# Handing the last sequence's rows over from SBUF, issuing the first expert weights from ScalarE, and writing "variance plus epsilon" in another form

**Trace summary.** How to read it: one execution, slowest core, us unless ns; L and a number is a source line. 1 busy time by engine, 2 the same in 40 slices (tenths; PEclk the granted TensorE clock), 3 DMA queues, 4 the chain that set the end, 5 groups by cost and what they waited for, 6 DMA issues and landing times. The chain is left out here.

```text
span 830.5 us, 12200 instructions
## 1 busy us (share of the span) xinstructions
PE 626.5 (75%) x2800; PEld 373.2 (45%) x2800; DVE 693.6 (84%) x1388; ACT 426.8 (51%) x903; POOL 625.6 (75%) x430
## 2 busy tenths in 40 slices
PE   2588788788788787797797768758998984299970
PEld 1233233433433432432442423337777774288870
DVE  4498999999999999999999999936888887167774
ACT  1658357367357357357357344315545440167761
POOL 2759899699699699699699699811667667148887
PEclk9978899899999899899899879879999995599995
DMA  6334434344344344434344433032122331676740
GB/s 180 122 116 158 153 141 155 116 150 155 116 150 155 122 143 155 130 136 155 136 129 155 142 123 128 11 69 62 58 79 64 115 100 45 200 235 213 240 140 25
DMA packets 60005, 107.44 MB, mean 129 GB/s; under 512 B 12760, under 2 KB 34470, under 8 KB 59954
## 3 DMA queue, kind: packets, MB, share of 16 engines
q1 hardware_dynamic: 56274, 99.83, 37.2%
q0 software_dynamic: 2784, 6.37, 2.2%
q10 hardware_dynamic: 896, 0.66, 0.2%
HBM read 82.86 MB, written 11.57 MB: 114 GB/s over the span
## 5 line engine op out<-in xcount | busy, mean ns | idle before, releaser
L361 POOL TENSOR_TENSOR hc<-hb,cR 128x1024 f32<-128x1024 f32 x127 | 297.7, 2358 | 54.6 <-DVE hb L677 49.8
L798 PE MATMUL pY<-hc,ident 128*128 128x512 f32 x508 | 257.1, 643 | 52.6 <-POOL hc L361 43.7
L477 ACT ACTIVATE pA<-delta,aneg 128x512 f32 (+1 forms) x256 | 174.2, 690 | 170.7 <-DVE hb L677 159.5
L798 PEld LDWEIGHTS pY<-hc,ident 128*128 128x128 f32 x508 | 98.8, 202 | 202.3 <-issue 120.0
L677 DVE TENSOR_TENSOR_SCAN hb<-pA,bt 128x512 f32<-128x512 f32 x144 | 167.3, 1203 | 0.4
L677 DVE TENSOR_TENSOR_SCAN hb<-pA,btp 128x512 f32<-128x512 f32 x112 | 135.6, 1210 | 10.3 <-ACT pA L477 9.2
L354 POOL TENSOR_TENSOR btp<-dtu,bR 128x1024 f32<-128x1024 f32 x56 | 132.2, 2361 | 5.7 <-ACT dtu L443 5.7
L665 DVE TENSOR_TENSOR bt<-pU,bR 128x1024 f32<-128x1024 f32 x72 | 86.3, 1199 | 1.2 <-ACT dtu L443 1.2
L755 PE MATMUL pre<-xnT,wtap 128*128 (+1 forms) x128 | 63.9, 649 | 3.2 <-DVE delta L606 2.1
L1280 ACT ACTIVATE a_pr<-a_pS,a_nmx 128x128 f32<-128x128 f32 x128 | 34.8, 383 | 34.3 <-DVE a_nmx L1370 34.3
L602 DVE SCALAR_TENSOR_TENSOR pre<-sq,pre 128x1024 f32<-128x1024 f32 x32 | 39.1, 1223 | 11.7 <-ACT sq L462 11.1
(11 more groups left out here) (215 smaller groups left out, 1070.1 us busy)
## 6 DMA issues: line engine op xcount, KB each, us to landing
bR<-bc_rows SPq DMA_DIRECT2D x64, 512.0 KB, 4.7
cR<-bc_rows SPq DMA_DIRECT2D x64, 512.0 KB, 3.9
m_w1s<-w1x SPq DMA_DIRECT2D x39, 322.0 KB, 3.1
m_rows<-ysort SPq DMA_DIRECT2D x39, 130.0 KB
a_xg<-x_grouped SPq DMA_DIRECT2D x16, 128.0 KB, 2.1
w1x<-in_L_ffn_W SPq DMA_DIRECT2D x8, 256.0 KB, 3.3
w<-in_L_ffn_W SPq DMA_DIRECT2D x8, 256.0 KB, 3.8
x_grouped<-xall SPq DMA_DIRECT2D x60, 32.0 KB, 1.9
```

The lines of the kernel that those rows point to most:

```text
L361: nc.gpsimd.tensor_tensor(hc[:, n % HCB], hb[:, n % 4], cR[:, n // 2 % RQ, n % 2].unsqueeze(1).to_broadcast([P, H, L]), ALU.mult).then_inc ...
L477: nc.scalar.activation(pA[:, h], at(delta, i, off=h * L), ACT.Exp, scale=aneg[:, h, n:n + 1]).then_inc(s_a, 1)
L798: mm = nc.tensor.matmul(pY[:, h], ident[:], hc[:, n % HCB, h], start=(n == 0), stop=(n == N - 1))
```

**Starting point.**

| What | Value |
|---|---|
| Runs before | 832.1, 834.2, 832.86 us |
| The profiled execution's own time | 832.23 us |
| Span of its trace | 830.5 us, 12,200 instructions |
| Busy: PE, DVE, ACT, POOL | 626.5, 693.6, 426.8, 625.6 us (75, 84, 51, 75%) |
| 416 to 478 us (one sequence in the loop) | DVE 59.66, POOL 54.52, ACT 35.59 us busy of 62 |
| 478 to 540 us (the last sequence) | DVE 60.32, POOL 57.50, ACT 24.95 us busy of 62 |
| 540 to 553 us (hand-over to attention) | DVE 4.47, PE 5.08, ACT 0.92, POOL 1.64 us busy of 13 |
| 553 to 715 us (attention, routing) | PE 128.22, DVE 120.02, POOL 89.74, ACT 68.04 us busy of 162 |
| 715 to 830 us (experts) | PE 80.70, POOL 76.48, DVE 71.07, ACT 65.44 us busy of 115 |

**Computes.**

```python
# 1. per sequence: layernorm, W_in, 4-tap convolution, silu, selective scan with 16 states, gate, W_out
def step(h, inp):
    dt_t, u_t, B_t, C_t = inp
    A_bar = jnp.exp(dt_t[..., None] * A)
    h = A_bar * h + dt_t[..., None] * B_t[:, None, :] * u_t[..., None]
    return (h, jnp.sum(h * C_t[:, None, :], axis=-1))
x = _layernorm(x + (x + y @ W_out))
# 2. x is read as (S=8 sequences, B=512, D=128); attention along S, four heads
y = _layer_norm(x + _mha(x, Wqkv, bqkv, Wo, bo), g1, be1)
# 3. top-1 routing to one of 8 experts by argmax(y @ Wg)
for e in range(E):
    m = (idx == e)[:, None]
    out = out + m * (relu(xf @ W1[e] + b1[e]) @ W2[e] + b2[e])
z = _layer_norm(y + out, g2, be2)
return _layernorm(x + z)
```

**Change tried.**

1. `x1` no longer lies in `xall` but in two slots of the attention's buffer `xg`. For the last sequence, four small SBUF to SBUF copies put the 16 rows of each of the first four groups in place; the other 112 rows of these groups are loaded from HBM once the stores of the sequence before are complete. The eight stores of the last sequence move into the attention block, ahead of the bias and weight loads on the sync queue, and the loads of the third group on wait for them.
2. The first four `w1s` loads, with the register loads of the expert numbers, move from the sync queue to ScalarE's, behind its padding writes.
3. "Variance plus epsilon" and the copy of the mean, in the first block, are written as `scalar_tensor_tensor` with a `max` of the same value in place of `tensor_scalar` and `tensor_copy`.
4. The constant row `cst` is made ahead of the last normalisation on VectorE, and ScalarE's copy of it ahead of that engine's DMA issues.

```diff
-        x1 = xall[:, 0:T]
+        x1 = aw["x1"]          # = aw["xg"][:, 2:4]
+        def last_rows(eng, k):
+            eng.wait_ge(s_x1, (NS - 1) * T + 1)
+            for g in range(2):
+                r = (2 * k + g) * TT
+                eng.dma_start(aw["xg"][P - TT:P, k, g], x1[r:r + TT, 0]).then_inc(aw["s_xg"][k], 16)
 # sync queue, end of the first block
-                store_x1(NS - 1)
-            sp.wait_ge(s_x1d, 16 * GT * NS)
+            sp.wait_ge(s_x1d, 16 * GT * (NS - 1))
             for k in range(2):
-                sp.dma_start(aw["xg"][:, k], x1_d[bass.ds(2 * k, 2)].rearrange("g p d -> p g d"))...
+                sp.dma_start(aw["xg"][0:P - TT, k], x1_d[bass.ds(2 * k, 2), 0:P - TT].rearrange("g p d -> p g d"))...
+            last_rows(sp, 0)
 # ScalarE, end of the first block
-            act.wait_ge(s_x1, NS * T)
-            for g in range(1, GT, 2):
-                nc.scalar.dma_start(x1_g[:, g, ...], x1[g * TT:(g + 1) * TT]).then_inc(s_x1d, 16)
             act.wait_ge(aw["s_cp"], 2)
             nc.scalar.copy(aw["cstb"][:], pA[:, 1, 256:256 + DM]).then_inc(aw["s_cc"], 1)
+            last_rows(act, 1)
 # VectorE, first block: token_stats, token_stats_out
-                nc.vector.tensor_copy(mean[:, bass.ds(s * T, T)], mv[:, :, 0])
-                nc.vector.tensor_scalar(ve[:, bass.ds(s * T, T)], mv[:, :, 1], EPS, None, ALU.add)
+                nc.vector.scalar_tensor_tensor(mean[...], mv[:, :, 0], 1.0, mv[:, :, 0], ALU.mult, ALU.max)
+                nc.vector.scalar_tensor_tensor(ve[...], mv[:, :, 1], EPS, mv[:, :, 1], ALU.add, ALU.max)
-                nc.vector.tensor_scalar(ve2[:], mv2[:, :, 1], EPS, None, ALU.add).then_inc(s_ve2, 1)
+                nc.vector.scalar_tensor_tensor(ve2[:], mv2[:, :, 1], EPS, mv2[:, :, 1], ALU.add, ALU.max).then_inc(s_ve2, 1)
-            last_normalise()
             dve.wait_ge(aw["s_cp"], 1)
             nc.vector.tensor_tensor(aw["cst"][:], pA[0:1, 1, 128:128 + DM], aw["bor"][:], ALU.add).then_inc(aw["s_cc"], 1)
+            last_normalise()
 # sync queue, attention block
+            for g in range(P // TT):
+                sp.dma_start(x1_d...[:, g, P - TT:P, :], aw["x1"][g * TT:(g + 1) * TT]).then_inc(aw["s_x1d"], 16)
             ... bias columns, expert_weights(0) ...
+            sp.wait_ge(aw["s_x1d"], 16 * (P // TT) * S)
+            for k in range(2):
+                sp.wait_ge(s_xg[k], 48)
             ...
-            sp.wait_ge(s_eid, 1)
-            es = shared["two_pairs"](eid_i, 0, mybir.EngineType.SP, E - 1)
-            sp.wait_ge(s_ew, 16 * shared["NEW"])
-            for m in range(2):
-                shared["load_w1"](sp, m, es[2 * m:2 * m + 2])
 # ScalarE, end of the attention block, behind its zero_padding
+            act.wait_ge(s_eid, 1)
+            es = shared["two_pairs"](eid_i, 0, mybir.EngineType.Activation, E - 1)
+            act.wait_ge(s_ew, 16 * shared["NEW"])
+            for m in range(2):
+                shared["load_w1"](act, m, es[2 * m:2 * m + 2])
```

More of the change, by code:

```diff
@@ L134, in build_mamba @@
         ident2 = sb("ident2", [P, P])
-        x1 = xall[:, 0:T]
+        x1 = aw["x1"]
+        s_x1d = aw["s_x1d"]
         pU = ps("pU", [P, H, L])
@@ L195, in build_mamba @@
         s_x1 = sem("x1_ready")
-        s_x1d = sem("x1_stored")
         VEC_B = [n for n in range(N) if n not in POOL_B]
@@ L277, in store_x1 @@
                 sp.wait_ge(s_x1, (s + 1) * T)
-                for g in range(0, GT, 2 if s == NS - 1 else 1):
+                for g in range(GT):
                     sp.dma_start(x1_g[:, g, bass.ds(s * TT, TT), :].rearrange("t p d -> p t d"),
@@ L301, in _ @@
                     body(i, i == 0, i == NS - 1)
-                store_x1(NS - 1)
-            sp.wait_ge(s_x1d, 16 * GT * NS)
+            sp.wait_ge(s_x1d, 16 * GT * (NS - 1))
             for k in range(2):
-                sp.dma_start(aw["xg"][:, k], x1_d[bass.ds(2 * k, 2)].rearrange("g p d -> p g d")).then_inc(aw["s_xg"][k], 16)
+                sp.dma_start(aw["xg"][0:P - TT, k], x1_d[bass.ds(2 * k, 2), 0:P - TT].rearrange("g p d -> p g d")).then_inc(aw["s_xg"][k], 16)
+            last_rows(sp, 0)
         NWL = 11
@@ L534, in _ @@
             nc.scalar.copy(aw["wgT"][:], pA[:, 1, 0:aw["E"]]).then_inc(aw["s_wc"], 1)
-            act.wait_ge(s_x1, NS * T)
-            for g in range(1, GT, 2):
-                nc.scalar.dma_start(x1_g[:, g, bass.ds((NS - 1) * TT, TT), :].rearrange("t p d -> p t d"),
-                                    x1[g * TT:(g + 1) * TT]).then_inc(s_x1d, 16)
             act.wait_ge(aw["s_cp"], 2)
             nc.scalar.copy(aw["cstb"][:], pA[:, 1, 256:256 + DM]).then_inc(aw["s_cc"], 1)
+            last_rows(act, 1)
         @block.vector
@@ L555, in token_stats @@
                 dve.wait_ge(s_mv, T * s + T)
-                nc.vector.tensor_copy(mean[:, bass.ds(s * T, T)], mv[:, :, 0]).then_inc(s_mean, 1)
-                nc.vector.tensor_scalar(ve[:, bass.ds(s * T, T)], mv[:, :, 1], EPS, None, ALU.add).then_inc(s_ve, 1)
+                nc.vector.scalar_tensor_tensor(mean[:, bass.ds(s * T, T)], mv[:, :, 0], 1.0, mv[:, :, 0], ALU.mult, ALU.max).then_inc(s_mean, 1)
+                nc.vector.scalar_tensor_tensor(ve[:, bass.ds(s * T, T)], mv[:, :, 1], EPS, mv[:, :, 1], ALU.add, ALU.max).then_inc(s_ve, 1)
             dve.wait_ge(s_x[0], 16)
@@ L930, in attention_weights @@
         "s_cc": sem("a_const_ready"),
+        "s_x1d": sem("x1_stored"),
         "s_xg": [sem("a_x_loaded0"), sem("a_x_loaded1")],
@@ L973, in vector_constants @@
             nc.vector.tensor_scalar(aw["mask"][:, g], mk_i[:], 0.0, -BIG, ALU.is_gt, ALU.mult).then_inc(s_const, 1)
+    assert L // P * DM == 2 * 2 * DM
+    aw["x1"] = aw["xg"][:, 2:4].rearrange("p k g d -> p (k g) d")
     aw["pool"], aw["vector"] = pool_constants, vector_constants
@@ L1151, in x_loaded @@
         def x_loaded(i, k, q):
-            return 16 * (2 * q + k // 2) + 16
+            return 16 * (2 * q + k // 2) + 48
         def scattered(q):
@@ L1178, in expert_weights @@
                                  W2[es].rearrange("e (b p) d -> p e b d", p=P)).then_inc(s_ew, 16)
+            for g in range(P // TT):
+                sp.dma_start(x1_d.rearrange("(t g) p d -> t g p d", g=P // TT)[:, g, P - TT:P, :].rearrange("t p d -> p t d"),
+                             aw["x1"][g * TT:(g + 1) * TT]).then_inc(aw["s_x1d"], 16)
             with nc.allow_non_contiguous_dma(reason="columns of biases"):
```

**Forecast.** The prediction took VectorE in the loop, the chain into the attention and the sync queue before the experts as bounds; 5.5 + 2.5 + 3.5 + 3.6 = 15.1 us less gave 817.8 us, range 812.5 to 823.5.

**After the run.** Run time went down by 0.95%.

The changed kernel takes 825.03 us, the median of 4 runs (823.82 to 826.8), against 833.07 us, now of 4 runs, for the kernel before: a ratio of 0.9905, 95% interval 0.988 to 0.9929. That is 8.0 us less, where 15.1 had been forecast; 825.03 lies above the stated range. The profiled execution took 823.82 us, its trace spans 822.1 us.

What follows compares the result with a forecast made beforehand.

Steps and rivals of the forecast that it cites:

- its three places: VectorE in the sequence loop, last normalisation to the attention's first transpose, and the sync queue between routing and experts.
- the epsilon form: VectorE's epsilon add: no more waiting for GpSimd, 5.5 us over six sequences and 2.5 us in the last.
- the hand-over of the last rows: Last normalisation to attention: direct copies issued about 546.6 let the first transpose start near 549.4, not 552.93: 3.5 us.
- the move of the first expert weights: Routing to experts: four weight loads and register loads run beside the rows on ScalarE's queue: 3.6 us.
- The prediction's other way to a slower kernel: Sequence loop: GpSimd sets the pace, shorter adds become waits; with the stores' delay near 836 us, chance of slower 0.03.
- The strongest way to the other side: Attention: eight stores before the third group's load cost more than gained; with GpSimd pacing near 836 us, chance of slower 0.03.

**Why the prediction held at two of its three places and failed at the first.**

The forecast was 817.8 us, a gain of 15.1; the measured time is 825.03 us, a gain of 8.0. Of the forecast, 8.0 us were to come from the epsilon form, 3.5 from the hand-over of the last rows and 3.6 from the move of the first expert weights. The first brought nothing; the other two together brought 8.0 where they had been priced at 7.1.

**The step that failed: "the scalar_tensor_tensor of the same size took 0.13 us every time", so the new form would free VectorE from waiting for GpSimd.** It had been priced at 8 us: 5.5 inside the loop and 2.5 in the last sequence. It brought nothing. With the new form as the only change the kernel took 833.04 us, ratio 1.0002 (0.9992 to 1.0012), and its adds still had a median of 1.06 us and a longest of 6.52. That the old form waits for GpSimd was read rightly; that the new one would not was read from an instruction that never met a busy GpSimd. The short ones, which make the shift of the mean, ran while GpSimd was idle: in the kernel before, the last began at 533.58 us, GpSimd's product had ended at 532.78 and the next began at 533.79. The same instruction took 4.59 us in the kernel that makes the add with a reduction, where it fell behind the start of a GpSimd product.

The instruction's form decides whether it waits, not its place: at the same place beside GpSimd's products the old `tensor_scalar` and the new `scalar_tensor_tensor` waited alike, and a `tensor_reduce` did not. The new form names the same value as two SBUF inputs, and other rows fit this reason. The last product of `hb` and `cR`, 128x512 and both in SBUF, took 1.28 us in the kernel before, where it began 0.73 us before the end of a GpSimd product, and 0.74 us in the kernel with the reduction, where it began 0.18 us before that end. The gate instruction of z, also a scalar_tensor_tensor, on 128x512 but with one input in PSUM, took 0.66 to 0.68 us all sixteen times in the kernels before and after, and 0.69 us wholly inside a GpSimd product in the kernel with the reduction. But one SBUF input isn't a safe sign: the old `tensor_scalar` had only one and took 6.44 us, while the aggregates of the statistics, which have one too, took 0.38 us for four inside a GpSimd product. The Trainium skill (SBUF — State Buffer, Who interferes with whom) says that a VectorE instruction with two SBUF inputs contends with a GpSimd instruction that reads SBUF, and names `tensor_scalar` and `copy` among those that can take the shared port pair by their performance mode. By these sentences the new form must wait and the old one can; the longest adds of either form, 6.69 and 6.44 us, agree. No run separates the number of inputs or the mode from the rest of the form, so this reason is argued, not shown.

**That the term existed is shown, and it was somewhat oversized.** With the same add as a `tensor_reduce` over the variance and a constant beside it, one SBUF input, all eight took 0.161 us and the kernel 818.72 us, 6.3 us below the changed one. The prediction's other way to a slower kernel had been that GpSimd paces the loop, so that shorter adds only turn into waits; that didn't happen either. The loop gave 5.0 us over six sequences where 5.5 had been put down. The last sequence gave 1.3 us where it had been 2.5: there the shift instruction took 4.59 us in its turn, and GpSimd sat idle for 1.88 us behind it, as long as it had behind the add (1.89). That this alone accounts for the difference is read from the order of the rows, not tested. The same Trainium skill section says that `tensor_reduce` never contends on this chip; the 0.161 us agree.

**The hand-over was read rightly and priced at 3.5 us, a little low.** From the last gate product to the first transpose of the attention it is 13.3 us before and 9.4 after, so 4.0 less: the trip to HBM and back is replaced by copies issued at 545.32 us, 2.4 us ahead of the transpose. They are issued 6.9 us after the last gate product, where 7.0 had been forecast. With everything but the move of the weights the kernel took 828.09 us, 4.9 less than before (interval 2.7 to 6.2), which includes the earlier order of the constant row. The strongest way to the other side had been that the eight stores, now ahead of the third group's load on the sync queue, hold the attention up. That didn't happen: from the attention's first transpose to the expert numbers it took 156.1 us after and 156.3 before.

**The move of the first expert weights was priced a little high, at 3.6 us.** Its loads and register loads no longer stand ahead of the rows on the sync queue. Alone it brought 3.0 us (829.95 against 832.96; ratio 0.9965, 0.9954 to 0.9976). The rows are issued 3.3 us sooner after the expert numbers, 4.9 in place of 8.2. Of this 1.3 us are given back, while weights and rows are in flight together with the DMA share at 1.00; the forecast had put nothing down for that. 1.1 us come back in the rest of the expert block: 0.5 of them between the first transpose and the first product with the weights (1.6 us before, 1.1 after), as TensorE no longer waits 0.43 us in between for the second pair of rows; the cause of the others wasn't tested.

**The main cause of the measured outcome** is thus the sum of two moves: the weights (3.0 us alone) and the hand-over with the order of the constant row (4.9 us in the medians), together 7.9 of the 8.0 us, and an epsilon form that is worth 0.0. What stays open is how the 4.9 us divide between the copies and the constant row, and the 0.9 us between 4.9 and the 4.0 of the traces: the interval doesn't tell them apart, and no run took the two edits singly. In the trace of the kernel with the weights put back, 0.8 us lie between the expert numbers and the row loads (7.4 in place of 8.2), with a cause that wasn't tested; with the weights on ScalarE's queue that stretch is 4.9 us with either hand-over. So that 3.0 and 4.9 add up to so nearly 8.0 is partly luck. The trace before gives an estimate for the row:

```profile
549.84 0.46 POOL L396 TENSOR_TENSOR a_dbe<-a_be2b,a_cstb 128x128 f32<-128x128 f32 x1 [3.62 <-ACT a_cstb L540]
```

This last step on the constant row ended 10.7 us after the last gate product (550.30 less 539.59), and the attention now starts 9.4 us after it. Left in its old order the row would by this estimate have cost up to 1.3 of the 4.0 us; by itself the new order would, by the same trace, have brought nothing, as the first transpose waited for the loaded rows. Neither was run.

**What to carry to other kernels.**

When a tiny VectorE instruction is shown as long, see whether its end falls on the end of a GpSimd instruction, and measure another form beside a busy GpSimd before it is chosen: an instruction that was short elsewhere is evidence only if GpSimd was busy beside it. The number of SBUF inputs is a hint, not a test, as `tensor_scalar` with one input waited like `scalar_tensor_tensor` with two. One way out with the same arithmetic is to lay a constant next to the value and sum the two with a reduction; then look for the next instruction with two SBUF inputs, since it may take the wait over, as the shift did with 4.59 us. Loads that don't depend on one another are worth splitting over two queues at a hand-over between stages, but expect to give part of the gain back where both fill the DMA engines (1.3 of 3.3 us here).

**What the runs showed of the hardware beyond what was expected.**

A waiting VectorE instruction isn't let in between GpSimd instructions that follow each other at once: the add on 128x4 elements took 6.41 to 6.69 us in the last sequence of all five kernels that make it with `tensor_scalar` or `scalar_tensor_tensor`, each time until the end of a run of three GpSimd instructions of 2.3 us each, of which the first had been running when it came. The shift took 4.59 us through two. The same add took 0.16 to 0.17 us where GpSimd was idle. And this wait appears in the profile as busy time of VectorE, not as idle time, so that the share of VectorE's busy time (84%) holds some of it.
